# Own steps for the last three batches in a staggered attention pipeline

## The diff under test

The order of the work is put into two tables. REGULAR holds the steps of before, as (step, offset of the period's batch); `at` looks a stage up and hands out what is due in a step. LAST gives some stages of batches 5, 6 and 7 other steps, as (period, step): the maxima 1 to 7 of batch 7 are in steps 1 to 7 of period 7, all its exps in steps 8 to 15 of the same period, and the output and pooling stages of batch 6 begin in step 12 of period 7, those of batch 7 in step 4 of period 8, ending in step 3 of period 9. From period 7 on the four shared banks are taken in turn. x1 and its two parts get two buffers, and where nothing is projected the reload of x for the sum with x1 is issued sooner. The lines below are cut; the same tables drive all engines.

```diff
-SHARED = [
-    ("PV0", -1, 2, ("pv_copied", 1)), ("TS", 1, 1, ("st_lo", 1)),
...
-]
+REGULAR = {
+    "TS": (0, 1), "TX": (1, 1), "Q": (2, 1), "K": (5, 1), "KS": (6, 1), "KS'": (7, 1), "VS": (9, 1), "SS": (10, 1),
+    "V": (11, 1), "V'": (13, 1),
+    "PV0": (0, -1), "PV1": (4, -1), "PV2": (8, -1), "PV3": (12, -1), "NAT": (14, -1),
+    "MT1": (1, -1), "MT0": (9, 0),
+    "AT": (1, -2), "WO": (3, -2), "X1T": (5, -2), "Z": (7, -2), "SB": (9, -2), "PT": (12, -2), "PO": (14, -2),
+    "PO'": (15, -2),
+    "max0": (0, 0), "max1": (2, 0), "max2": (4, 0), "max3": (6, 0),
+    "max4": (8, 0), "max5": (10, 0), "max6": (12, 0), "max7": (14, 0),
+    "exp0": (12, 0), "exp1": (14, 0), "exp2": (0, -1), "exp3": (2, -1),
+    "exp4": (4, -1), "exp5": (6, -1), "exp6": (8, -1), "exp7": (10, -1),
+    "st_hi": (1, 1), "xt_hi": (2, 1), "q_copy": (3, 1), "k_hi": (7, 1), "prod_hi": (9, 1), "ss_copy": (11, 1),
+    "vs_copy": (11, 1), "v_copy": (15, 1),
+    "pv_copy0": (1, -1), "pv_copy1": (5, -1), "pv_copy2": (9, -1), "pv_copy3": (13, -1),
+    "mt_copy1": (1, -1), "mt_copy0": (9, 0), "p_self": (4, -1),
+    "at_hi": (2, -2), "x1_hi": (5, -2), "x1t_hi": (6, -2), "tanh": (8, -2), "pool_p": (11, -2), "pt_hi": (13, -2),
+    "st_lo": (1, 1), "xt_lo": (3, 1), "prod": (8, 1), "group_max0": (8, 0), "group_max1": (16, 0),
+    "p_arg": (2, -1), "num": (14, -1),
+    "at_lo": (2, -2), "x1": (4, -2), "hidden": (6, -2), "x1t_lo": (7, -2), "masked": (10, -2), "pt_lo": (13, -2),
+    "out": (16, -2),
+    "vs_p": (1, -1), "q_lo": (3, 1), "x1_lo": (5, -2), "prod_lo": (9, 1), "attn": (14, -1), "x_bo": (15, -1),
+    "store": (16, -2),
+}
+LAST = {
+    5: {"PT": (7, 13), "pt_hi": (7, 14), "pt_lo": (7, 14), "PO": (7, 15)},
+    6: {"exp3": (7, 1), "exp4": (7, 4), "exp5": (7, 5), "exp6": (7, 6), "exp7": (7, 7),
+        "PV1": (7, 2), "pv_copy1": (7, 3), "PV2": (7, 6), "pv_copy2": (7, 7), "PV3": (7, 8), "pv_copy3": (7, 9),
+        "NAT": (7, 10), "num": (7, 10), "attn": (7, 11), "x_bo": (7, 12),
+        "AT": (7, 12), "at_hi": (7, 13), "at_lo": (7, 13), "WO": (7, 14), "x1": (7, 15),
+        "x1_hi": (8, 0), "x1_lo": (8, 0), "X1T": (8, 1), "hidden": (8, 0), "x1t_hi": (8, 2), "x1t_lo": (8, 2),
+        "Z": (8, 3), "tanh": (8, 4), "SB": (8, 5), "masked": (8, 6), "pool_p": (8, 6),
+        "PT": (8, 8), "pt_hi": (8, 9), "pt_lo": (8, 9), "PO": (8, 10), "PO'": (8, 10), "out": (8, 11),
+        "store": (8, 11)},
+    7: {"max1": (7, 1), "max2": (7, 2), "max3": (7, 3), "group_max0": (7, 4), "MT0": (7, 5), "mt_copy0": (7, 5),
+        "max4": (7, 4), "max5": (7, 5), "max6": (7, 6), "max7": (7, 7), "group_max1": (7, 8),
+        "MT1": (7, 9), "mt_copy1": (7, 9),
+        "exp0": (7, 8), "exp1": (7, 9), "exp2": (7, 10), "exp3": (7, 11),
+        "exp4": (7, 12), "exp5": (7, 13), "exp6": (7, 14), "exp7": (7, 15),
+        "p_arg": (7, 9), "p_self": (7, 13), "vs_p": (7, 14),
+        "PV0": (7, 11), "pv_copy0": (7, 12), "PV1": (7, 12), "pv_copy1": (7, 13), "PV2": (7, 14),
+        "pv_copy2": (7, 15), "PV3": (8, 0), "pv_copy3": (8, 1),
+        "NAT": (8, 2), "num": (8, 3), "attn": (8, 3), "x_bo": (8, 5),
+        "AT": (8, 4), "at_hi": (8, 5), "at_lo": (8, 5), "WO": (8, 6), "x1": (8, 7), "x1_hi": (8, 8), "x1_lo": (8, 8),
+        "hidden": (8, 8), "X1T": (8, 9), "x1t_hi": (8, 10), "x1t_lo": (8, 10), "Z": (8, 11), "tanh": (8, 12),
+        "SB": (8, 13), "masked": (8, 14), "pool_p": (8, 14), "PT": (9, 0), "pt_hi": (9, 1), "pt_lo": (9, 1),
+        "PO": (9, 2), "PO'": (9, 2), "out": (9, 3), "store": (9, 3)},
+}
...
-        x1 = sb("x1", [P, KB, D])
-        x1_hi = sb("x1_hi", [P, KB, D], F32R)
-        x1_lo = sb("x1_lo", [P, KB, D], F32R)
+        x1 = sb("x1", [P, 2, KB, D])
+        x1_hi = sb("x1_hi", [P, 2, KB, D], F32R)
+        x1_lo = sb("x1_lo", [P, 2, KB, D], F32R)
...
+        def at(name, i, k, s):
+
+            step, offset = REGULAR[name]
+            due = []
+            if s == step and live(i, k + offset):
+                if not isinstance(i, int) or name not in LAST.get(2 * i + k + offset, {}):
+                    due.append((i, k + offset))
+            if isinstance(i, int):
+                due += [(m // 2, m % 2) for m in sorted(LAST) if LAST[m].get(name) == (2 * i + k, s)]
+            return due
+
+        def takes(n):
+
+            for s in range(STEPS):
+                for name in TAKES:
+                    for i, k in at(name.strip("'"), n // 2, n % 2, s):
+                        yield name, 2 * i + k
+
+        TAKEN = [(n, take) for n in range(-1, B + 2) for take in takes(n)]
+        REGULAR_TAKES = [(name, m - 3) for name, m in takes(3)]
+        TAKEN_BANKS = {}
+        for n, take in TAKEN:
+
+            turn = (turn + 1) % BANKS if n >= B - 1 else BANKS - 1
+            TAKEN_BANKS[take] = turn if n >= B - 1 else BANK[take[0]]
+
...
+                last = not live(*nxt)
...
                     place_max(*prv, 1)
+                    if last:
+                        load_again(*prv)
...
+                    for c in at("x1_lo", i, k, s):
+
+                        pool.wait_ge(x1_hi_done, count(*c, 1, 1))
+                        if (n := count(*c, 1, -1)) is not None:
+                            pool.wait_ge(po_ready, n)
+                        nc.gpsimd.tensor_tensor(x1_lo[:, c[1] % 2], x1[:, c[1] % 2], x1_hi[:, c[1] % 2].bitcast(F32),
+                                                ALU.subtract).then_inc(x1_lo_done, 1)
...
-                    if s % 2 == 0:
-                        if live(*b):
-                            scores_for_max(*b, s // 2)
-                        who = b if s >= LAG else prv
-                        if live(*who):
-                            scores_for_exp(*who, (s - LAG) % SLOTS // 2)
-                    if s % 4 == 0 and live(*prv):
-                        pv(*prv, s // 4, i, k)
...
+                    for j in range(NJ):
+                        for c in at(f"max{j}", i, k, s):
+                            scores_for_max(*c, j)
+                    for j in range(NJ):
+                        for c in at(f"exp{j}", i, k, s):
+                            scores_for_exp(*c, j)
+                    for g in range(NG):
+                        for c in at(f"PV{g}", i, k, s):
+                            pv(*c, g)
```

More of the change, by code:

```diff
@@ new lines, in bank_of, with bank_free @@
+        def bank_of(name, i, k):
+            return TAKEN_BANKS[name, 2 * i + k] if isinstance(i, int) else BANK[name]
+        def bank_free(name, i, k):
+            if isinstance(i, int):
+                take = (name, 2 * i + k)
+                earlier = [t for _, t in TAKEN[:[t for _, t in TAKEN].index(take)] if TAKEN_BANKS[t] == TAKEN_BANKS[take]]
+                if not earlier:
+                    return None, None
+                other, m = earlier[-1]
+                reader, done = TAKES[other]
+                return sems[reader], PER_BATCH.get(reader, 1) * m + done
+            idx = [other for other, _ in REGULAR_TAKES].index(name)
+            period = k - REGULAR_TAKES[idx][1]
+            for back in range(idx - 1, idx - 1 - len(REGULAR_TAKES), -1):
+                other, offset = REGULAR_TAKES[back]
+                if BANK[other] == BANK[name]:
+                    reader, done = TAKES[other]
+                    kk = period + offset - (back < 0)
+                    return sems[reader], count(i, kk, PER_BATCH.get(reader, 1), done)
@@ L370, in period @@
                         place(k_spill, k_rows[par], k_placed, g)
[L371 to L375, removed]
+                if live(*prv) and not last:
+                    load_again(*prv)
             def load_weight(n):
@@ L448, in period @@
             def period(i, k):
[L449 to L462, removed]
@@ L472, in period @@
[L472 to L479, removed]
-                    ones_rows(1)
[L481 to L499, removed]
@@ L551, in period @@
             def period(i, k):
-                b, nxt, prv, old = (i, k), (i, k + 1), (i, k - 1), (i, k - 2)
                 first = isinstance(i, int) and i < 0
[L554 to L557, removed]
+                for s in range(STEPS):
+                    for c in at("st_hi", i, k, s):
+                        act.wait_ge(st_ready, count(*c, 1, 1))
+                        if (n := count(*c, 1, 0)) is not None:
                             act.wait_ge(vs_ready, n)
-                        nc.scalar.activation(st_hi[:], ps_any[:, bank_free("TS", i, k)[0]], ACT.Copy
+                        nc.scalar.activation(st_hi[:], ps_any[:, bank_of("TS", *c)], ACT.Copy
                                              ).then_inc(st_hi_done, 1)
@@ new lines, in period @@
+                    for g in range(NG):
+                        for c in at(f"pv_copy{g}", i, k, s):
+                            pv_copy(*c, g)
+                    for g in range(NM):
+                        for c in at(f"mt_copy{g}", i, k, s):
+                            max_rows_copy(*c, g)
```

(196 more changed lines are left out.)

451 lines of the change are left out of this document (171 added, 280 removed).

## The computation

```python
query = side + b_self
q = heads(query @ Wq + bq)
k = heads(concat([x + b_prev, query]) @ Wk + bk)
v = heads(concat([x, side]) @ Wv + bv)
score = concat([where(mask, q @ k_prev.T * SCALE, -inf), (q * k_self).sum(-1) * SCALE], -1)
x1 = x + (softmax(score) @ v) @ Wo + bo                 # weight of the last column times v_self
s = tanh(x1 @ W1 + b1) @ v_pool                         # one score a row
p = softmax(where(mask_of_kind(j, l), s[l], -1e30))     # 256 x 256
out = x1 + (p @ x1) / cnt
```

## Baseline

| | |
|---|---|
| median of three executions | 289.73 us |
| the profiled execution, its span | 288.65 us, 287.0 us |
| PE, DVE, ACT, POOL busy | 84%, 65%, 55%, 27% |
| PE busy from 190 to 215 us | 24.27 of 25 us |
| PE busy from 230 to 245, 245 to 260, 260 to 275, 275 to 287 us | 11.39, 10.46, 8.32 of 15 us, 3.99 of 12 us |

### One profiled run, no edit

One profiled execution on the slowest core, in us unless ns is written; L12 is line 12 of the kernel. 1 busy time (PEld: TensorE's weight loads), 2 busy tenths in 40 slices (PEclk: granted clock), 3 DMA queues, 4 the chain that ended last, 5 costly groups with the idle time before them and its releaser, 6 DMA issues.

```text
span 287.0 us, 6087 instructions
## 1 busy us (share of the span) xinstructions
PE 239.8 (84%) x2100; PEld 188.8 (66%) x2100; DVE 185.5 (65%) x384; ACT 157.1 (55%) x297; POOL 76.2 (27%) x87
## 2 busy tenths in 40 slices
PE   2986897699799999999999999999998768765643
PEld 1985776377577877777778687778776545534522
DVE  2659755266577777777976777688858667334231
ACT  4351323376477657674867486667666465671220
POOL 8035021031115113411431152126102403214101
PEclk9999579599999999999999999999999889999757
DMA  6379437822963394449525961783187110200001
GB/s 152 96 247 244 100 110 214 195 76 89 237 140 134 105 224 127 144 146 204 160 86 171 193 193 37 207 163 112 37 228 146 39 39 0 78 0 8 29 2 37
DMA packets 28021, 35.50 MB, mean 124 GB/s; under 512 B 4440, under 2 KB 24416, under 8 KB 28000
## 3 DMA queue, kind: packets, MB, share of 16 engines
q1 hardware_dynamic: 27360, 33.12, 43.9%
q0 software_dynamic: 640, 2.10, 2.0%
HBM read 20.26 MB, written 14.69 MB: 122 GB/s over the span
## 4 chain that ended last, share of the span: by engine, by line
PE 65%; DVE 13%; DMA 7%; issue 7%; ACT 4%; SPq 2%; POOL 0%; ACTq 0%; DVEq 0%
PE ps_any L1001 21%; PE ps_any L1055 11%; PE ps_max L1029 9%; PE ps_any L1008 7%; PE ps_exp L1042 4%; PE ps_any L1220 3%; DMA k_rows<-k_spill 3%; PE ps_any L1155 3%; DVE s_max L802 2%; DMA k_spill<-k_lo 2%; DVE x1t_lo L885 2%; DVE pool_pt_lo L952 2%; DMA x_sb<-in_x 2%; DVE bv_cast L769 2%; PE ps_any L1115 2%
## 5 line engine op out<-in xcount | busy, mean ns | idle before, releaser
L802 DVE TENSOR_REDUCE s_max<-ps_max 128x4 f32<-128x1024 f32 x64 | 78.0, 1219 | 25.2 <-PE ps_max L1029 25.2
L530 ACT ACTIVATE pt<-ps_exp 128x1024 f32<-128x1024 f32 x64 | 65.6, 1025 | 50.8 <-PE ps_exp L1042 50.2
L1029 PE MATMUL ps_max<-k_rows,q_rows 49*128 49x256 f32 x256 | 33.7, 342 | 11.2 <-DMA k_rows<-k_spill 6.5
L1055 PE MATMUL ps_any<-pt,v_aug 128*32 128x256 f32 x512 | 35.5, 396 | 1.2 <-ACT pt L530 1.2
L1029 PEld LDWEIGHTS ps_max<-k_rows,q_rows 49*128 49x128 f32 x256 | 20.2, 194 | 21.9 <-issue 10.8
L488 POOL TENSOR_TENSOR attn<-num,rden 128x256 f32<-128x256 f32 x16 | 9.6, 622 | 66.2 <-DVE rden L942 66.2
L1042 PE MATMUL ps_exp<-q_rows,k_rows 51*128 51x256 f32 x256 | 26.8, 287 | 0.0
L1055 PEld LDWEIGHTS ps_any<-pt,v_aug 128*32 128x32 f32 x512 | 13.7, 111 | 11.8 <-issue 2.7
L477 POOL TENSOR_TENSOR prod_lo<-prod,prod_hi 128x512 fp32r<-128x512 f32 x8 | 10.3, 1283 | 42.2 <-ACT prod_hi L626 42.2
L1042 PEld LDWEIGHTS ps_exp<-q_rows,k_rows 51*128 51x128 f32 x256 | 20.3, 191 | 1.1 <-issue 0.9
L1001 PE MATMUL ps_any<-st_hi,w_hi 128*128 128x256 f32 x64 | 20.9, 326 | 0.0
(11 more groups left out here) (145 smaller groups left out, 612.7 us busy)
## 6 DMA issues: line engine op xcount, KB each, us to landing
q_rows<-q_spill SPq DMA_DIRECT2D x32, 192.0 KB, 4.4
k_rows<-k_spill SPq DMA_DIRECT2D x32, 192.0 KB
q_spill<-q_hi SPq DMA_DIRECT2D x16, 256.0 KB, 2.5
k_spill<-k_hi SPq DMA_DIRECT2D x16, 256.0 KB, 2.5
s_sb<-in_fside_BxSxS SPq DMA_DIRECT2D x8, 256.0 KB, 3.3
x_sb<-in_x SPq DMA_DIRECT2D x8, 256.0 KB, 2.8
q_spill<-q_lo SPq DMA_DIRECT2D x8, 256.0 KB, 2.2
k_spill<-k_lo SPq DMA_DIRECT2D x8, 256.0 KB, 3.2
```

Of the source, the lines that this page charges most:

```text
L530: nc.scalar.activation(pt[:, 2 * j % 8:2 * j % 8 + 2], ps_exp[:], ACT.Exp).then_inc(p_ready, 1)
L802: nc.vector.tensor_reduce(s_max[:, j // MJ, :, :, j % MJ].rearrange("p t e -> p e t"), ps_max[:], AX.X, ALU.max).then_inc(max_found, 1)
L1029: last = pe.matmul(ps_max[:, e, t], q_rows[par][rows, j, P * t:P * t + P], k_rows[par][rows, j, :], start=True, stop=True)
L1055: last = pe.matmul(bank[32 * c:32 * c + 32, 0, :], v_aug[par][:, t, h, :], pt[:, h % 8, t, :], start=(t == 0), stop=(t == KB - 1), skip_gr ...
```

## Expected

Behind period 6 nothing is saturated; maxima waiting two steps each and in-order chains set the time. Exps 9 us earlier minus 3 us of tail, with rounding for copies, save 6 to 6.7 of 289.73: 283.2 us, range 279.5 to 287.5.

## Measured

New time over old: 0.9729, so faster.

The changed kernel takes 281.21 us (median of four executions, 279.09 to 281.62) against 289.55 us for the kernel before on the same chip; the ratio is 0.9729 with a 95% interval of 0.9680 to 0.9778. The profiled execution has a span of 279.9 us against 287.0.

A forecast was written before the change was run, and what follows sets the result against it.

The forecast's parts named there:

- main term: Period 7: batch 7's eight maxima in consecutive steps take 16 to 17 us instead of 24.9, ending near 234 us.
- exps that end 9 us earlier: Batch 7's eight exps, begun near 234 us, take 14 us; the last ends near 248 us instead of 256.84.
- a tail that grows by 3 us: Behind the last exp: batch 7's 30.2 us chain keeps all links; batch 6's chain just ahead adds 3 us of waits.
- VectorE's other work in that stretch: During batch 7's maxima: VectorE has about 5 us of splits and sums of other batches, some of it in gaps.
- the second buffer of x1 and the reload of x: Double buffer of x1 and earlier reload of x: take waits out and add no work; no separate size given.
- The way to the other side: Batch 5's in-order waits keep steps long, exps gain only 3 us, staggered chains cost it: 289.5 us; within 2% 0.40.

The follow-up runs named there:

- The second pair of profiles: The kernel before and the changed kernel, both unchanged, run once more on one chip with profiles: 288.64 us and 280.01 us.

## Review

### Why the prediction held, and which of its steps did not

The main cause of the gain: the new steps of the last three batches **together with** the shared PSUM banks taken in turn. Each was run without the other, always with the second buffer of x1 and the earlier reload of x, and this is the time, with the part from the first maximum of batch 7 to the last sum behind it:

| | banks of before | banks in turn |
|---|---|---|
| old steps | 289.1 us (65.3) | 284.5 us (61.7) |
| own steps | 287.8 us (64.6) | 281.2 and 280.0 us (56.3 and 55.1) |

The kernel before took 289.5 us beside them (63.7 and 65.0). With the new steps but the old banks the ratio to it was 0.989 with an interval of 0.977 to 1.001: no gain that is sure. With both it was 0.973 and 0.965. Taking the banks in turn is worth 4.6 us in the old steps and 6.6 to 7.8 us in the new ones by the medians. Behind the first maximum, where the varying start has no part, it's 3.5 and 8.3 to 9.5 us, the new steps alone bring under 1 us, and both together 8.9 to 10.1 (from 65.3; two profiles of one kernel differ by up to 1.3 us there).

- **The time and its main term.** Forecast were 283.2 us, in a range of 279.5 to 287.5, from exps that end 9 us earlier and a tail that grows by 3 us. The time was 281.2 us. Eight consecutive maxima, counted from the first one's product to the last one's reduction, were put at 16 to 17 us, from 24.9. They took 17.7 and 16.6 us in two profiles of the change. This step held within 1 us, though VectorE's other work in that stretch was put at about 5 us and was 7.4 in the kernel before.
- **The exps came less early than forecast.** They were to take 14 us and end 9 us earlier. They took 15.0 us, and the last one ended 6.1 us earlier behind the first maximum in one pair of profiles (32.3 us instead of 38.4) and 8.6 in the other (31.1 instead of 39.7). The last one stands on TensorE behind the twelve output products of batch 6 (1.63 us), and ScalarE idled 1.65 us for it. With the same maxima and exps but the output chains one behind the other, the last exp ended 29.5 us behind the first maximum. So the chain of batch 6 beside them cost 1.6 to 2.8 us ahead of the last exp, where the forecast had put its 3 us behind it.
- **The tail went the other way. This term failed.** Behind the last exp the two chains side by side were to cost 3 us more than 30.2. They took 28.8 us, 1.4 us less. Step by step: to the copy of attn's transposition 0.6 us less; the stretch from there to x1 1.2 us less, since the twelve output products ran at a granted clock of 1.0, where it had been 0.50 before; from x1 to the last sum 0.5 us more, which is all that can be seen there of a cost of the chain ahead. The second pair of profiles gives 1.3 us less. The two errors, 0.4 to 2.9 us in the exps and 4.3 to 4.4 us in the tail, have opposite signs, so the total came closer than its terms. That is luck: the time was forecast 2 to 3 us too long.
- **The part that was not seen: the banks.** The prediction priced the second buffer of x1 and the reload of x ("take waits out, and add no work") and said nothing of the banks. The buffer and the reload alone left the kernel at 289.1 us, no gain. The banks carry the sum: with the new steps and the banks of before, six products waited 6.15 us in all for a reader of another batch's stage that shared nothing but the bank, and the granted clock was 0.62, 0.53 and 0.71 in three stretches, where one profile of the change had 1.0 from 214 to 262 us and the other one dip to 0.50 near 232 us. Of the 8.3 us lost between the first maximum and the last sum, 4.5 lie ahead of the last exp, with only 1.6 us of these waits and with all three stretches of low clock, and 3.8 behind it, with 4.6 us of waits. So the waits alone don't explain the loss. Whether they caused the fall of the clock isn't settled.
- **The way to the other side, "each step stays as long, the chains cost 3 us", came true in no run.** No gain came in other ways. With the maxima alone in consecutive steps the kernel took 288.2 us: the last maximum came 6 us earlier, but the exps of batch 6 were held up behind the maxima on TensorE, and the last exp came 3.2 us later than with all old steps. With maxima and exps moved but one output chain behind the other it took 291.3 us: the exps ended 9 us earlier than before and TensorE then walked through 18 us of chain with 10.7 us of work. The staggering turned these earlier exps into time: the last sum began 56.3 us behind the first maximum instead of 68.6. This pair of runs has the banks taken in turn in both.

Why the banks can't simply be shared without waiting: the Trainium skill, "PSUM — Partial Sum Buffer", section "PSUM bank collisions raise a hardware error", says that the hardware doesn't arbitrate between two engines that access the same 32 partitions of one bank, and that they have to be kept apart by a semaphore, in the simple version one for each bank. No run here shows a collision. What the runs show is the wait that this takes: with fixed banks a product started 0.04 us behind the end of the other stage's reader. The Trainium skill, "Perfetto Trace Analysis", section "Matmuls", says that independent groups of products should rotate through different banks, so that one is emptied while the next is filled; the two columns of the table agree (289.1 against 284.5 us, 287.8 against 281.2 and 280.0).

### What to carry to other kernels

When the order of stages changes, choose their buffers anew: a bank assignment that costs 4.6 us in one order made unrelated stages wait for each other more in another, and taking the banks in turn puts the most products between two users of one bank. A stage that is moved earlier gives time only if what follows it is moved too; otherwise ask which chain will run alone. Test a change that has several parts with each part alone and with both, since here the steps and the banks were worth 1.3 us (not clear of noise) and 4.6 us alone (from 289.1) and 7.9 to 9.1 together.

### What the runs showed of the hardware

- **The start of the same instructions differs between executions by up to 6 us.** In eight profiles of kernels whose instructions are the same up to there, the first maximum of batch 7 began at 213.9 to 220.2 us (the change's own two: 218.8 and 217.0). The granted clock from 20 to 45 us differed too, 0.70, 0.79, 0.80 and 0.93 in four of them, but does not order them: in them the first maximum began at 217.1, 215.0, 218.8 and 216.1 us. The Trainium skill, "TensorE: Matmul & The Clock Gate", section "What's actually happening", says that the number of slow products at a kernel's start varies from run to run; that the early clock varies, these profiles show too. A profile's span alone misjudges the parts of this change: with the maxima alone moved it was 284.0 us and with all old steps 283.7, but behind the first maximum the first took 65.2 us and the second 61.7. The distance between two fixed instructions came again within 1.3 us in two profiles of the kernel before (63.7 and 65.0) and of the change (56.3 and 55.1).
- **The same twelve products took 2.91 or 1.69 us, behind gaps that differ by half a microsecond.** In the kernel before TensorE idled 1.61 us ahead of the twelve output products of batch 7 and 1.02 us ahead of the transposition before them, and they took 2.91 us at 0.50. With the same steps and the banks in turn the second gap was 0.54 us, and they took 1.69 us at 1.0. A second profile of the kernel before, and one with old steps and old banks, had the gap of 1.02 us and 0.53 and 0.50 again. But the change had 1.09 us ahead of the transposition and 1.18 ahead of the products, and they ran at 1.0. So the gap ahead of the transposition doesn't decide by itself, and what makes the clock fall here is not shown. A run with old steps and twelve unused products put between the transposition and the output products didn't test it, since without them the clock was at 1.0 already.
